# Three FFN blocks of a layer stack: FP32 matrix products replaced by pairs and triples of 16-bit products

**Profile.** One profiled execution on the slowest core, in us unless ns is written; L12 is line 12 of the kernel. 1 busy time (PEld: TensorE's weight loads), 2 busy tenths in 40 slices (PEclk: granted clock), 3 DMA queues, 4 the chain that ended last, 5 costly groups with the idle time before them and its releaser, 6 DMA issues. The chain is left out here.

```text
span 2224.9 us, 37410 instructions
## 1 busy us (share of the span) xinstructions
PE 1851.9 (83%) x13672; PEld 1372.4 (62%) x13672; DVE 1009.9 (45%) x3005; ACT 862.7 (39%) x2377; POOL 193.9 (9%) x314
## 2 busy tenths in 40 slices
PE   1889896848858588558898977799999999999886
PEld 1666675447556485546666765576777777766665
DVE  3666754775866778746666642111111111111102
ACT  1434442745546456424353432232323232323231
POOL 1211201001010010012121100000000000000000
PEclk8999996969879799779999985555555555555556
DMA  6000000000000000000000000000000000000000
GB/s 156 1 1 0 0 1 1 2 1 3 2 1 3 2 2 2 1 1 1 1 0 1 1 1 1 1 1 5 1 6 1 5 1 5 1 5 1 5 1 10
DMA packets 12015, 13.03 MB, mean 6 GB/s; under 512 B 1648, under 2 KB 10640, under 8 KB 11280
## 3 DMA queue, kind: packets, MB, share of 16 engines
q1 hardware_dynamic: 11840, 10.77, 1.8%
HBM read 8.67 MB, written 2.10 MB: 5 GB/s over the span
## 5 line engine op out<-in xcount | busy, mean ns | idle before, releaser
L1006 ACT ACTIVATE r_state<-r_scan 32x4 f32<-32x4 f32 x1024 | 166.9, 163 | 592.6 <-PE r_scan L941 589.3
L941 PEld LDWEIGHTS r_scan<-r_state,rnnA 128*32 128x32 f32 x2048 | 186.3, 141 | 253.3 <-issue 153.6
L941 PE MATMUL r_scan<-r_state,rnnA 128*32 128x4 f32 x2048 | 275.4, 205 | 52.1 <-ACT r_state L1006 52.1
L286 PEld LDWEIGHTS f_down<-moe,f_hT 128*128 128x128 f32 x2048 | 251.3, 194 | 56.9 <-issue 54.0
L277 PE MATMUL f_up<-f_x2T,moe 128*128 128x512 f32 x512 | 248.8, 610 | 11.6 <-ACT f_hT L193 11.6
L286 PE MATMUL f_down<-moe,f_hT 128*128 128x128 f32 x2048 | 254.0, 278 | 0.0
L463 DVE SCALAR_TENSOR_TENSOR x_all<-f_down,f_weight,x_all 128x128 f32 (+1 forms) x512 | 144.1, 344 | 166.6 <-PE f_down L286 163.9
L193 ACT ACTIVATE f_hT<-f_up 128x512 f32<-128x512 f32 x256 | 149.9, 598 | 139.0 <-PE f_up L277 137.6
L1618 DVE TENSOR_TENSOR att_big<-at_ring,att_big 128x512 f16<-128x512 f32 x192 | 123.9, 685 | 49.2 <-ACT att_big L1300 48.4
L277 PEld LDWEIGHTS f_up<-f_x2T,moe 128*128 128x128 f32 x512 | 90.5, 195 | 90.0 <-issue 63.5
L1300 ACT ACTIVATE att_big<-at_ring 128x512 f16<-128x512 f32 x192 | 111.4, 596 | 66.5 <-PE at_ring L1433 64.6
(11 more groups left out here) (241 smaller groups left out, 3202.2 us busy)
## 6 DMA issues: line engine op xcount, KB each, us to landing
x_all<-in_x SPq DMA_DIRECT2D x4, 512.0 KB, 6.1
moe<-in_moe SPq DMA_DIRECT2D x2, 1024.0 KB, 7.1
out<-x_all SPq DMA_DIRECT2D x8, 256.0 KB, 2.3
bin<-in_bin SPq DMA_DIRECT2D x2, 256.0 KB, 7.6
mlp<-in_mlp SPq DMA_DIRECT2D x2, 256.0 KB, 6.0
att_big<-in_att_wq SPq DMA_DIRECT2D x1, 512.0 KB, 11.2
att_big<-in_att_wk SPq DMA_DIRECT2D x1, 512.0 KB, 13.2
att_big<-in_att_wv SPq DMA_DIRECT2D x1, 512.0 KB, 14.9
```

The costliest lines, as they stand in the source:

```text
L286: last = nc.tensor.matmul(down[e % 2][:, s * 128:(s + 1) * 128], hT[c % H_RING][:, s * 128:(s + 1) * 128], w2[:, c * 128:(c + 1) * 128], s ...
L941: nc.tensor.matmul(scan[b][0:STATE, NB * t:NB * (t + 1)], rnnA[:, :], last, start=False, stop=(t == 127), skip_group_check=True).then_inc( ...
L1006: nc.scalar.activation(state[b][0:STATE, NB * t:NB * (t + 1)], scan[b][0:STATE, NB * t:NB * (t + 1)], ACT.Tanh).then_inc(s_tanh, 1)
```

**Starting point.**

- median of 3 runs: 2225.17 us
- lowest and highest: 2221.37, 2228.36 us
- span of the profiled execution: 2224.9 us
- last phase within it: 1304.5 us to the end
- busy: TensorE, weight loads, VectorE, ScalarE, GpSimd: 1851.9, 1372.4, 1009.9, 862.7, 193.9 us
- instructions: 37410

**Reference program.**

```python
x = x + 0.5 * _L0_ffn_ref(...)                  # attention and 8 experts
x = x + _L0_attn_ref(...)                       # hierarchical attention
x = x + 0.5 * _L0_ffn_ref(...)
x = x + 0.5 * _L1_ffn_ref(_layernorm(x), ...)   # block a: binary FFN
x = x + _L1_attn_ref(_layernorm(x), ...)        # block r: recurrence and MLP
x = x + 0.5 * _L1_ffn_ref(_layernorm(x), ...)   # block z: the same binary FFN
...
def _L1_ffn_ref(x, w1, b1, w2, b2):             # 128 -> 512 -> 128
    binarize = lambda w: mean(abs(w), axis=1, keepdims=True) * sign(w)
    h = gelu(einsum('bsd,hd->bsh', x, binarize(w1)) + b1)
    return einsum('bsh,dh->bsd', h, binarize(w2)) + b2
...
def _L1_attn_ref(x, A, Bm, C, D, ln_w, ln_b, W1, b1, W2, b2):
    # for each of the 1024 tokens t, one after the other, in all 4 sequences:
    state = tanh(state @ A.T + x_t @ Bm.T)      # 32 numbers
    out_t = state @ C.T + x_t @ D.T
    y = layernorm(out + x) * ln_w + ln_b
    return y + gelu(y @ W1.T + b1) @ W2.T + b2  # 128 -> 512 -> 128
```

**Modification.** All three FFNs are computed with 16-bit operands.

- **Binary FFNs (a, z).** The stationary or moving weight is the bare sign, exact in FP16. The activation is split into a high FP16 half and a low one, so a 128x128 block is two FP16 products instead of one FP32 product. The row means alpha are applied afterwards: those of w1 as the scale of the GELU activation, those of w2 by a multiplication of the result with `alpha2_row` in `v_update_bin`, where the bias is now added separately by GpSimd (`add_bias`).
- **MLP (r).** Both sides are split; a block is three FP16 products (high by high, high by low, low by high). The scale `ln_w` is folded into the up weights and `ln_b` into the bias.
- **Splitting.** `v_nT` writes a high and a low half (two VectorE instructions where there was one, with a drain between). For each GELU chunk of 128x512 GpSimd writes the high half (`hi_h`) and VectorE the low half (`v_lo_h`), 12 of each in a full group. The GELU itself still goes to the FP32 buffers.
- **Down products chunk by chunk.** `down_piece` now goes through one chunk for all four sequences before the next, and waits for that chunk's low half alone.
- **Order.** `SLOTS` and the GELU lists are rewritten to 124 pieces in slots 0 to 123; `BURST` goes. The GELUs of groups 0 and 1 of block a, before the scan, become one instruction per chunk.
- **Preparation.** `split_weights` takes the place of `binarize`: signs, alphas, maxima over all partitions with a GpSimd reduction, the scale factors, and the halves of the MLP weights.

The number of pieces of each kind, the scan's own products and the turn, mix and input pieces stay as they are.

```diff
@@ -557,41 +577,81 @@
             def _(act):
                 for i, w in enumerate((w1, w2)):
                     nc.scalar.activation(sgn[:, i, :, :], w, ACT.Sign).then_inc(s_sign, 1)
+                act.wait_ge(s_factor, 1)
+                for n, src in (("mlp1", lnw1), ("mlp2", S["mlp2"])):
+                    nc.scalar.activation(S[n + "_hi"][:, :], src[:, :], ACT.Copy, scale=S[n + "_up"]).then_inc(s_hi, 1)
...
+            @block.gpsimd
+            def _(pool):
+                pool.wait_ge(s_top, 1)
+                pool.partition_all_reduce(alltop[:, :], top[:, :], 128, bass.bass_isa.ReduceOp.max).then_inc(s_alltop, 1)
...
+                dve.tensor_scalar(lnw1[:, :], S["mlp1"][:, :], S["lnw_rnn"], None, ALU.mult)
...
+                dve.tensor_reduce(top[:, 3:4], S["mlp2"][:, :], AX.X, ALU.max, apply_absolute_value=True)
+                dve.drain()
+                dve.tensor_reduce(top[:, 1:2], lnw1[:, :], AX.X, ALU.max, apply_absolute_value=True)
...
-                dve.tensor_scalar(alpha[:, 0:FC], alpha[:, 0:FC], 1.0 / D, None, ALU.mult)
-                dve.tensor_scalar(alpha[:, FC:FC + 1], alpha[:, FC:FC + 1], 1.0 / (FC * 128), None, ALU.mult)
-                dve.drain()
-                dve.wait_ge(s_sign, 2)
-                for i, w in enumerate((w1, w2)):
-                    for c in range(FC):
-                        a = alpha[:, c:c + 1] if i == 0 else alpha[:, FC:FC + 1]
-                        dve.scalar_tensor_tensor(sgn[:, i, c, :], sgn[:, i, c, :], a, w[:, c, :],
-                                                 ALU.mult, ALU.subtract)
-                dve.drain()
-                for i, w in enumerate((w1, w2)):
-                    dve.tensor_tensor(sgn[:, i, :, :], sgn[:, i, :, :], w, ALU.add).then_inc(s_bin, 1)
-
+                dve.tensor_scalar(spread[:, :], alpha[:, FC:FC + 1].broadcast_to([128, 128]), 1.0 / (FC * 128), None,
+                                  ALU.mult).then_inc(s_bin, 1)
...
+                dve.wait_ge(s_alltop, 1)
+                dve.tensor_scalar(alltop[:, :], alltop[:, :], LEAST_TOP, None, ALU.max)
+                dve.drain()
...
+                dve.tensor_scalar(S["mlp1_up"], inv[:, 1:2], W_TOP, None, ALU.mult)
+                dve.tensor_scalar(S["mlp2_up"], inv[:, 3:4], W_TOP, None, ALU.mult)
+                dve.drain().then_inc(s_factor, 1)
...
+                for i, n in enumerate(("sign1", "sign2")):
                     dve.wait_ge(s_turn, i + 1)
                     dve.tensor_copy(S[n][:, :], banks[i][:, :])
+                dve.wait_ge(s_turn, 3)
+                dve.tensor_scalar(S["alpha2_row"][:, :], banks[2][:, 0:128], S["bin_back"], None, ALU.mult)
+                for i, (n, src) in enumerate((("mlp1", lnw1), ("mlp2", S["mlp2"]))):
+                    dve.wait_ge(s_hi, i + 1)
+                    dve.scalar_tensor_tensor(S[n + "_lo"][:, :], src[:, :], S[n + "_up"], S[n + "_hi"][:, :], ALU.mult,
+                                             ALU.subtract)
 
             @block.tensor
             def _(pe):
+                for c in range(FC):
+                    last = nc.tensor.matmul(banks[3][:, c:c + 1], S["mlp1"][:, c * 128:(c + 1) * 128], S["lnb_rnn"],
+                                            start=True, stop=True)
+                last.then_inc(s_shift, 1)
...
+        nT = {"p": [sb(f"nT_p{i}", [128, 512]) for i in range(2)]}
+
+        nT16 = {k: [sb(f"nT_{k}_{e}", [128, 512], F16) for e in ("hi", "lo")] for k in FFNS}
+        H16 = {k: [[sb(f"h_{k}_{e}{c}", [128, 512], F16) for e in ("hi", "lo")] for c in range(FC)] for k in FFNS}
 
         state = [sb(f"state{i}", [128, 512]) for i in range(2)]
         mixed = sb("mixed", [128, NB, D])
+                def hi_h(k, g, c):
+
+                    pool.wait_ge(s_h[k], ONE + FC * g + c + 1)
+                    pool.wait_ge(s_down[k], ONE + g)
+                    pool.tensor_scalar(H16[k][c][0][:, :], H[k][c][:, :], H_UP[k], None, ALU.mult).then_inc(s_hhi[k], 1)
+
+                def add_bias(k, g):
+
+                    pool.wait_ge(s_xn[k], ONE + g + 1)
+                    pool.tensor_tensor(grp(g), grp(g), rows[:, 3, :].unsqueeze(1).broadcast_to([128, NB, D]),
+                                       ALU.add).then_inc(s_bias[k], 1)
+
+                def body(g):
+                    post, a_next = g >= 1, g + 2 < GROUPS
+                    if post:
+                        rsqrt("r", g - 1)
+                    if a_next:
+                        hi_h("a", g + 2, 0)
+                        add_bias("a", g + 2)
+                    rsqrt("a", g + 3)
+                    if a_next:
+                        hi_h("a", g + 2, 1)
+                        hi_h("a", g + 2, 2)
+                    if post:
+                        for c in range(FC):
+                            hi_h("r", g - 1, c)
+                    if a_next:
+                        hi_h("a", g + 2, 3)
+                    if post:
+                        rsqrt("z", g - 1)
+                        add_bias("z", g - 1)
+                        for c in range(FC):
+                            hi_h("z", g - 1, c)
+                    rsqrt("p", g + 2)
+
...
-                        dve.tensor_copy(nT[k][g % 2][:, :], MISC[k][:, :]).then_inc(s_nT[k], 1)
+                    hi, lo = nT16[k]
+                    dve.tensor_copy(hi[:, :], MISC[k][:, :])
+                    dve.drain()
+                    dve.tensor_tensor(lo[:, :], MISC[k][:, :], hi[:, :], ALU.subtract).then_inc(s_nT[k], 1)
+
+                def v_lo_h(k, g, c):
+
+                    dve.wait_ge(s_hhi[k], FC * g + c + 1)
+                    hi, lo = H16[k][c]
+                    dve.scalar_tensor_tensor(lo[:, :], H[k][c][:, :], H_UP[k], hi[:, :], ALU.mult,
+                                             ALU.subtract).then_inc(s_hlo[k], 1)
 
                 def v_update_bin(k, g):
                     dve.wait_ge(s_down[k], ONE + g + 1)
-                    dve.scalar_tensor_tensor(resid[:, :, :], MISC[k][:, :].rearrange("p (s d) -> p s d", d=D), 0.5,
-                                             rows[:, 3, :].unsqueeze(1).broadcast_to([128, NB, D]), ALU.mult, ALU.add)
-                    dve.drain()
+                    dve.tensor_tensor(resid[:, :, :], MISC[k][:, :].rearrange("p (s d) -> p s d", d=D),
+                                      alpha2_row[:, :].unsqueeze(1).broadcast_to([128, NB, D]), ALU.mult)
+                    dve.drain()
+                    dve.wait_ge(s_bias[k], g + 1)
                     dve.tensor_tensor(grp(g), grp(g), resid[:, :, :], ALU.add).then_inc(s_x[k], 1)
                     dve.drain()
 
@@ -758,8 +867,8 @@
 
                 def v_update_mlp(g):
                     dve.wait_ge(s_down["r"], ONE + g + 1)
-                    dve.tensor_tensor(grp(g), post_misc[:, :].rearrange("p (s d) -> p s d", d=D), grp(g),
-                                      ALU.add).then_inc(s_x["r"], 1)
+                    dve.scalar_tensor_tensor(grp(g), post_misc[:, :].rearrange("p (s d) -> p s d", d=D), S["mlp2_back"],
+                                             grp(g), ALU.mult, ALU.add).then_inc(s_x["r"], 1)
                     dve.drain()
 
                 def body(g):
@@ -774,19 +883,32 @@
                         v_norm("r", g - 1, mixed)
                     if p_next:
                         v_nT("p", g + 1)
+                    if a_next:
+                        v_lo_h("a", g + 2, 0)
                     if post:
                         v_nT("r", g - 1)
                     if a_ahead:
                         v_stats("a", g + 3, grp(g + 3))
+                    if a_next:
+                        v_lo_h("a", g + 2, 1)
+                        v_lo_h("a", g + 2, 2)
                     if post:
                         v_resid(g - 1)
+                        v_lo_h("r", g - 1, 0)
                     if a_ahead:
                         v_norm("a", g + 3, grp(g + 3))
+                    if post:
+                        for c in range(1, FC):
+                            v_lo_h("r", g - 1, c)
+                    if a_next:
+                        v_lo_h("a", g + 2, 3)
                     if post:
                         v_update_mlp(g - 1)
                         v_stats("z", g - 1, grp(g - 1))
                         v_norm("z", g - 1, grp(g - 1))
                         v_nT("z", g - 1)
+                        for c in range(FC):
+                            v_lo_h("z", g - 1, c)
                     if a_next:
                         v_update_bin("a", g + 2)
                         v_stats("p", g + 2, grp(g + 2))
...
@@ -830,20 +956,32 @@
                         pe.wait_ge(s_h["a"], ONE + FC * min(g + 4, GROUPS))
                     else:
                         pe.wait_ge(s_h[k], ONE + FC * g + c - 1)
-                ins = nc.tensor.matmul(UP[k][c % len(UP[k])][:, s * 128:(s + 1) * 128], W1[k][:, c * 128:(c + 1) * 128],
```

(45 more changed lines are left out.)

**After the run.** New time over old: 0.903, so faster.

The changed kernel takes 2008.9 us (median of four runs, 2006.0 to 2011.4) beside 2226.8 us of the kernel before; the ratio is 0.903, 95% interval 0.901 to 0.905. The forecast was 2000 (range 1972 to 2080), faster. The profiled execution has a span of 2009.5 us, and that of before 2224.9. Windows over the four stretches of the last phase say where the 215.4 us are. Their columns are length, then busy time and instructions of PE, PEld, DVE, ACT and POOL, then granted clock, DMA share and GB/s: preparation, first statistics to the scan, scan, tail.

The account below looks back on a forecast made before the run. TensorE's FP32 FFN pieces, not the chain, were taken to bound most scan steps. 2224.9 - 232.5 (scan) + 3 (ScalarE) + 5 (misses) + 3 (preparation) - 3 (tail) = 2000.4, so 2000 us, range 1972 to 2080.

Parts of the forecast that it names:

- The step price: Scan steps with an FFN piece of n FP16 records: 0.524 us binary (n = 2), 0.631 MLP (n = 3); 0.53 and 0.64 taken.
- the small term: The -0.03 us in the step price: a piece's first FP16 weight load shows nothing, where FP32 shows 0.16.
- The scan stage: All eight scan groups: 598.9 us against 831.4, 232.5 less; a full group 76.0 instead of 110.64.
- The 5 us for misses: Scan: 5 us added for small misses where pieces wait for halves or norms, slacks being 0.5 us or more.
- 3 for ScalarE: Scan: 3 us added for GELU pieces that now have a scale pointer, bounded by 0 to 0.18 us more each.
- Late halves: Rival: GpSimd and VectorE hinder each other in the scan, some 5 us a group, 40 us, total 2040; chance 0.18.
- First statistics to the scan: Blocks a of groups 0 and 1 before the scan: shorter GELU and products against added halves, 0, bounds -3 to +4 us.
- Preparation: Weight preparation before the first statistics: 3 us longer, bounds 2 to 8.
- Tail: Behind the scan: earlier down products against 2 more crossings for each of two FFNs, -3 us, bounds -6 to +3.
- The weight load: Rival: each scan step with a piece pays 0.16 us as in FP32, 0.71 and 0.82, total 2117; chance 0.11.
- The clock: Rival: the scan runs at 2.4 GHz, a full group 64 us, all eight 510, total 1910; chance 0.04.
- Records overlap: Against the rival that a step's FP16 records don't overlap, 0.41 us each, steps 1.01 and 1.42, total 2377; chance 0.02.

Follow-up runs that it names:

- edges: Changed kernel with VectorE instead of GpSimd making the high halves outside the scan (block a groups 0 and 1; r and z group 7): 2003.5 us.
- petop: Changed kernel with VectorE making the high halves outside the scan, and the preparation's maximum over partitions made by TensorE instead of GpSimd: 1999.3 us.
- oldorder: Changed kernel with down products again sequence by sequence, the first of a group waiting for all four chunks' low halves, still 16-bit: 2051.8 us.
- poolwarm: Changed kernel with one small GpSimd operation on a scratch tile right after the maximum over partitions: 2007.5 us.

**Why the prediction was right, and where not.**

**The step price (right).** 0.20 - 0.03 + 0.107 n + 0.14 gave 0.524 and 0.631; measured 0.527 and 0.633, and the same line holds at n = 4 and 6 (0.740, 0.953). The sign of the small term was right too: no FP16 weight load shows, the doubted point on which 115 or 232 us hung. The measured prices lie 0.003 and 0.007 below the values that the sum took. The rule of the Trainium skill cited there ("TensorE: Matmul & The Clock Gate", on Fast Weight Load) agrees: PEld spends 0.10 to 0.15 us on an FP16 load in the rows above, where an FP32 load of 128 columns takes 0.18 us or more at the same clock in both traces (the scan's row of 0.18 holds two loads of 32 columns), and none of it holds the next record up.

**The scan stage (right).** 598.9 before the small terms, measured 598.0. The 5 us for misses and 3 for ScalarE were hardly needed: a GELU piece of 128x128 takes 0.44 instead of 0.35 us, yet only the two MLP pieces of a group that wait for a GELU lose by it (steps 40 and 44, 0.73 instead of 0.63).

**Late halves (wrong in their size, harmless in the scan).** A high half costs GpSimd 1.60 to 1.72 us in the mean of a block, outside the bound of 1.2, which had been taken from rows of two-input additions. GpSimd is busy 27.7 us in a full group where "at most 17" stood, 183 of 598 us in all. VectorE waited 156 us for high halves in the scan, but PE's waits on low halves come to 10.5 us over the whole last phase: the order leaves enough steps in between. Two lines by form:

```profile
L753 POOL TENSOR_SCALAR r_h_z_hi<-r_h_post,scales 128x512 f16<-128x512 f32 x32 | 55.0, 1721 | 69.8 <-ACT r_h_post L1109 69.8
...
L835 DVE SCALAR_TENSOR_TENSOR r_h_z_lo<-r_h_post,scales,r_h_z_hi 128x512 f16<-128x512 f32 x32 | 25.3, 790 | 83.4 <-POOL r_h_z_hi L753 83.4
```

**First statistics to the scan (the step that failed).** "I take nothing, bounds -3 to +4" was +10.5. Some 4 us are GpSimd's gap after its maximum over partitions (edges to petop, 3.9 in this stretch and 0.7 in the preparation); 1.5 are the slow high halves with VectorE beside them (edges). The other 5.1 are in petop still. There TensorE's wait of 3.0 us for the first half of the second group is read from the trace and not tested by a run; the rest is the pace of the halves against a lower granted clock, which no run takes apart. The forecast had the halves "added to the chain" and put that at nothing against shorter GELUs and products. In the scan a half has twelve steps to hide behind, here it has none.

**Preparation (right)** at +3.0. **Tail (mis-sized):** -3 was -0.3, because the chunk order's gain is spent on GpSimd's halves; with VectorE's it is -3.4 (edges), and oldorder's tail is 7.0 us longer. **Earlier phases:** 4.7 us of the profiled difference lie in code that did not change. Over the fourteen profiled executions of this study the preparation starts at 1302.9 to 1310.1, so this is the scatter of that part and no effect.

**Rivals.** Late halves was wrong as a scan-wide cost, and what is true of it sits at the edges. The weight load does not show. The clock stayed at half. Records overlap. The sum missed by 9.1 us in the profiled executions: 10.5 ahead of the scan, 4.7 of scatter, 2.7 in the tail, less 8.8 of scan terms not needed. That the misses of 10.5 and 8.8 have opposite signs is luck; the scan's own 232.5 us is not.

**What to carry to other kernels.**

Where a serial chain and pieces of other work share TensorE, price a piece from three rows (to its first load, record to record, drain) and compare with the bare step: below that floor fewer records buy nothing, above it each costs its full cadence. Splitting operands for 16-bit products moves work to slower engines. It is free where the order leaves many steps between the half and its product, and it costs in the stretches before and after the loop, so look at those by themselves, give the halves there to the fastest engine, and see what stands ahead of them in its program. Read every wait on "issue" in the profile as a price that the change may incur again.

**What was not expected of the hardware.**

- GpSimd's next ordinary operation after a maximum over partitions comes 7.0 to 7.5 us behind a pair of `MODIFY_POOL_CONFIG` records (7.0 in before and poolwarm, 7.5 in the changed kernel), and the pair comes with that next operation: in the changed kernel 4.7 us after the maximum ended. The Trainium skill ("GPSIMD Engine Reference", section "2.1 Instruction dispatch") has about 6 us for the first call of newly loaded code; the row agrees in kind, and petop shows it gone with the operation.
- A GpSimd scaling of 128x512 from FP32 to FP16 takes 1.56 us at least and 1.72 in the mean of block z, more than its addition of two arrays (1.26). VectorE does the same in 0.48. The Trainium skill ("GPSIMD Engine Reference", section "4.1 Engine selection") calls one-input operations there roughly line-rate; a factor of three does not agree.
- Beside a GpSimd addition or scaling, VectorE's normalization of 128x128 with one array input went from 0.34 to as much as 1.28 us, and four low halves took 4.17 us, 1.04 each instead of 0.75. The contention that the forecast quoted for two inputs is there, and the normalization, with one, has it too; the page's sentence also names VectorE instructions in a 2-port mode, and no run here shows whether this is one.
- TensorE ran at half clock through 100 us windows in which it was never idle, by the profile's busy share, and at full clock for 10 to 34 us at a time in a kernel with fewer records in its bare steps. The cause is open.
